# Score maxima of the odd heads by way of a bf16 copy in SBUF

### Which function is being tuned?

```python
qkv = (h @ w_qkv + b_qkv).reshape(B, N, 3, nh, hd).transpose(2, 0, 3, 1, 4)
q, k, v = (qkv[0], qkv[1], qkv[2])
attn = jax.nn.softmax(jnp.einsum('bhqd,bhkd->bhqk', q, k) * hd ** (-0.5), axis=-1)
o = jnp.einsum('bhqk,bhkd->bhqd', attn, v).transpose(0, 2, 1, 3).reshape(B, N, C)
```

### Which lines change?

Of each pair of heads the even one is reduced from PSUM as before. The odd one is copied by ScalarE as bf16 into a new SBUF tile sc, which releases its PSUM tile. Twice per unit VectorE takes four odd heads together: it takes the maximum of the two halves of each row's 256 scores, then of the halves of those 128, and reduces the 64 that are left. The two gelus of an expert are placed separately in ScalarE's order, after the second and the third third of a group. The transpose of the maxima waits for both groups of odd heads by a semaphore of their own.

```diff
+    ODD_AT = {4: (0, 4), 7: (4, 8)}
...
+        sc = sb("sc", [P, HP, NT, T], BF16)
...
+            def scores_out(u, heads):
+
+                for h in heads:
+                    if h % 2:
+                        name = ("s", u, h)
+                        written(act, name)
+                        release(nc.scalar.copy(sc[:, h // 2, :, :],
+                                               D(name)[:, :].rearrange("p (n k) -> p n k", n=NT)), name)
...
+                    for i in range(3):
+                        if u + 1 < NU:
+                            scores_out(u + 1, scores_at(u, g, i))
+                        if i >= 1 and u >= 1:
+                            for e in mlp_at(u - 1, g)[0]:
+                                hidden(u - 1, 2 * e + i - 1)
                     if g == SPREAD_AT and 2 * B <= u + 2 < NU:
                         first_parts(u + 2)
                     if g == 1 and u >= 1:
                         modulate_mlp(u - 1)
-                    if u >= 1:
-                        for e in mlp_at(u - 1, g)[0]:
-                            hidden(u - 1, e)
...
+            def odd_maxima(u, lo, hi):
+
+                for pair in range(lo, hi):
+                    used(dve, ("s", u, 2 * pair + 1))
+                n = T
+                while n > T // 4:
+                    n //= 2
+                    link(nc.vector.tensor_tensor(sc[:, lo:hi, :, 0:n], sc[:, lo:hi, :, 0:n], sc[:, lo:hi, :, n:2 * n],
+                                                 ALU.max))
+                nc.vector.tensor_reduce(nm[u % 2][:, :, HP + lo:HP + hi].rearrange("p n h -> p h n"),
+                                        sc[:, lo:hi, :, 0:n], AX.X, ALU.max, negate=True).then_inc(nm_done, 1)
...
-            for h in range(H):
+            for h in range(0, H, 2):
                 maxima(0, h)
+            odd_maxima(0, 0, HP // 2)
+            odd_maxima(0, HP // 2, HP)
...
-                            for h in scores_at(u, g, i):
+                            for h in scores_at(u, g, i)[::2]:
                                 maxima(u + 1, h)
+                            if i == 0 and g in ODD_AT:
+                                odd_maxima(u + 1, *ODD_AT[g])
...
-                used(pe, ("s", u, H - 1))
+                used(pe, ("s", u, H - 2))
+                pe.wait_ge(nm_done, 2 * (u + 1))
```

More of the change, by code:

```diff
@@ L395, in cond_sequence_kernel @@
         r1_done = sem("r1_done")
+        nm_done = sem("nm_done")
         p3_done = sem("p3_done")
@@ L832, in maxima, with hidden @@
                 release(nc.scalar.copy(nmT[:, :], D(name)[:, :].bitcast(BF16)[0:H, 0:T]), name)
-            def hidden(u, e):
+            def hidden(u, k):
                 L = u // B
[L837 to L849, removed]
+                group = hidden_chunks(L)[k]
+                name = ("g", u, k)
+                e0, c0, rows = group[0]
+                n = len(group)
+                at = experts_before(u) + e0
+                written(act, name)
+                if at == 0 and k == 0:
+                    act.wait_ge(v_out, 16)
+                if at >= 2 and c0 == 0:
+                    written(act, fc2_job(at - 2))
+                release(nc.scalar.activation(G[0:rows, at % 2, c0:c0 + n, :], A(name)[0:rows, 0:n, :],
+                                             ACT.Gelu_apprx_tanh), name)
             def modulate_mlp(u):
@@ L872, in _ @@
             used(act, ("rep", NL - 1))
+            scores_out(0, range(H))
             maxima(0)
@@ L1084, in maxima @@
                     written(dve, ("nm", u - 2))
-                release(nc.vector.tensor_reduce(nm[u % 2][:, :, h % 2 * HP + h // 2], D(name)[:, :].rearrange("p (n k) -> p n k", n=NT),
+                release(nc.vector.tensor_reduce(nm[u % 2][:, :, h // 2], D(name)[:, :].rearrange("p (n k) -> p n k", n=NT),
                                                   AX.X, ALU.max, negate=True), name)
+            def odd_maxima(u, lo, hi):
[8 more added lines that the diff above has]
+                                        sc[:, lo:hi, :, 0:n], AX.X, ALU.max, negate=True).then_inc(nm_done, 1)
             def residual(u):
```

### What does the profiler show before the change?

One profiled execution on the slowest core, in us unless ns is written; L12 is line 12 of the kernel. 1 busy time (PEld: TensorE's weight loads), 2 busy tenths in 40 slices (PEclk: granted clock), 3 DMA queues, 4 the chain that ended last, 5 costly groups with the idle time before them and its releaser, 6 DMA issues.

```text
span 748.9 us, 10996 instructions
## 1 busy us (share of the span) xinstructions
PE 534.5 (71%) x3506; PEld 324.3 (43%) x3506; DVE 485.9 (65%) x1557; ACT 258.4 (34%) x334; POOL 236.3 (32%) x574
## 2 busy tenths in 40 slices
PE   3594788636656466679678866967896768979766
PEld 2361313413323233347445534734573445656544
DVE  7526887878788787874765667377656764553421
ACT  0200212413314224246256543625462431414201
POOL 5100044455445455633323323331423330000000
PEclk9755756856757767579778976975897875766856
DMA  7234122501102011020002000200110020000000
GB/s 205 93 93 134 41 73 64 177 16 47 47 0 72 1 28 46 2 71 1 2 1 62 11 0 2 72 0 1 38 35 2 1 71 1 1 2 1 1 24 8
DMA packets 47450, 29.03 MB, mean 39 GB/s; under 512 B 6004, under 2 KB 45462, under 8 KB 47268
## 3 DMA queue, kind: packets, MB, share of 16 engines
q1 hardware_dynamic: 47394, 28.34, 13.2%
HBM read 22.28 MB, written 5.94 MB: 38 GB/s over the span
## 4 chain that ended last, share of the span: by engine, by line
PE 46%; DVE 32%; POOL 9%; issue 9%; ACT 3%; SPq 1%; DMA 1%; POOLq 0%; DVEq 0%; ACTq 0%
PE A L1766 10%; DVE nm L1085 6%; PE D L1786 5%; PE D L1575 3%; PE O L1613 3%; DVE vb L1281 3%; PE D L1700 2%; PE D L1527 2%; PE A L1771 2%; PE D L1797 2%; DVE Pt L1145 2%; PE A L1599 2%; POOL qsc L715 2%; POOL rstd L681 2%; POOL qsc L709 1%
## 5 line engine op out<-in xcount | busy, mean ns | idle before, releaser
L886 ACT ACTIVATE PT<-A 128x1024 f32<-128x1024 f32 x96 | 98.2, 1023 | 148.5 <-PE A L1599 148.3
L1085 DVE TENSOR_REDUCE nm<-D 128x2 bf16<-128x512 f32 x192 | 123.7, 688 | 22.2 <-PE D L1575 21.1
L709 POOL TENSOR_TENSOR qsc<-qsc,phalf 64x1 f32<-64x1 f32 x64 | 36.6, 573 | 226.5 <-DVE qsc L1282 226.5
L1766 PE MATMUL A<-h2T,W 128*128 128x256 f32 (+1 forms) x240 | 99.0, 508 | 1.6 <-ACT h2F L859 1.2
L1575 PE MATMUL D<-KS,QS 54*128 54x256 bf16 x384 | 45.7, 320 | 73.5 <-DVE nm L1085 63.7
L1613 PE MATMUL O<-PT,V 128*32 128x256 f32 x768 | 66.1, 467 | 6.8 <-DVE ob L1110 5.6
L1786 PE MATMUL D<-W,G 128*128 128x144 f32 (+1 forms) x480 | 69.5, 298 | 1.3 <-ACT G L848 1.3
L1786 PEld LDWEIGHTS D<-W,G 128*128 128x128 f32 (+1 forms) x480 | 64.7, 200 | 7.8 <-issue 5.3
L681 POOL TENSOR_TENSOR rstd<-ve,mhalf 128x2 f32<-128x2 f32 x24 | 16.8, 698 | 138.3 <-DVE ve L1007 138.3
L1575 PEld LDWEIGHTS D<-KS,QS 54*128 54x128 bf16 x384 | 14.6, 100 | 102.0 <-issue 56.3
L1766 PEld LDWEIGHTS A<-h2T,W 128*128 128x128 f32 (+1 forms) x240 | 45.9, 239 | 27.1 <-issue 23.4
(11 more groups left out here) (261 smaller groups left out, 996.0 us busy)
## 6 DMA issues: line engine op xcount, KB each, us to landing
parts_scratch<-parts SPq DMA_DIRECT2D x36, 144.0 KB
QS<-parts_scratch SPq DMA_DIRECT2D x144, 36.0 KB
KS<-parts_scratch SPq DMA_DIRECT2D x144, 36.0 KB
W<-in_L_cond_w_dram SPq DMA_DIRECT2D x10, 288.0 KB
gates<-gates_scratch SPq DMA_DIRECT2D x3, 576.0 KB, 5.4
W<-in_L_cond_W_dram SPq DMA_DIRECT2D x1, 1134.0 KB
WF<-in_L_cond_w_dram SPq DMA_DIRECT2D x5, 216.0 KB
x<-in_x_dram SPq DMA_DIRECT2D x4, 144.0 KB, 2.5
```

The costliest lines, as they stand in the source:

```text
L709: link(nc.gpsimd.tensor_tensor(norm, qsc[:, 0:1], phalf[0:DR, :], ALU.pow))
L886: release(nc.scalar.activation(PT[:, n % NPT, :, :], A(name)[:, :, :], ACT.Exp, scale=SCALE), name)
L1085: release(nc.vector.tensor_reduce(nm[u % 2][:, :, h % 2 * HP + h // 2], D(name)[:, :].rearrange("p (n k) -> p n k", n=NT), AX.X, ALU.max, ...
L1766: mm(o, W1[L][:, e, c * P:c * P + rows], h2T[:, :], start=True, stop=False)
```

### How fast was the old version?

| what | value |
|---|---|
| median of 3 runs | 750.8 us (750.77 to 750.99) |
| the profiled execution | 750.62 us, span 748.9 us |
| TensorE busy | 534.5 us (71%) |
| VectorE busy | 485.9 us (65%) |
| ScalarE busy | 258.4 us (34%) |
| GpSimd busy | 236.3 us (32%) |

### What was expected?

The chain that ended last was put 46% on TensorE, 32% on VectorE and 3% on ScalarE. From 750.8 us, 6 for relief and 5 for draining came off and 4 for later transposes on: about 744, range 729 to 758 us.

### Faster or slower?

Run time went down by 1.7%.

The kernel after takes 736.6 us (median of 4 runs, 733.77 to 740.56) where the kernel before takes 750.8 us: a ratio of 0.983 with a 95% interval of 0.9805 to 0.9856. The profiled execution took 740.56 us, the slowest of its four, with a span of 738.8 us (from the first to the last record); the profiled one of before took 750.62 us, with a span of 748.9 us.

What follows compares the result with a forecast made beforehand.

Steps and rivals of the forecast that it cites:

- VectorE's relief: Maxima of the scores: 66 us removed from VectorE, 47 us added, 19 us net off, a third on the chain: 6 us gained.
- The rate of the halvings: VectorE's groups of four odd heads: at the f32-to-bf16 cast's rate about 2.0 us each, at the f32 rate at most 2.7.
- The rival to the prediction: Halvings at f32 rate save VectorE almost nothing, ScalarE's copies hold score buffers and gelus longer: about 758 us; slower by over 0.2%: 0.29.
- Draining a pair by two engines: TensorE's waits for score buffers: a pair drained in 0.69 us instead of 1.38, a quarter of 34 waits, 5 us gained.
- The later transposes: Last head pair, before the transpose of the maxima: second halvings cost up to 2.0 us in each of 11 units, 4 us counted.
- The sum of what was foreseen: Whole kernel: 750.8 - 6 - 5 + 4, about 744 us.
- ScalarE's 56 us of copies: ScalarE's odd-head copies: 96 of some 0.58 us, 56 us on an engine that the chain hardly touches.

### Why was the prediction right, and for the wrong reason?

The prediction was 744 us, in a range of 729 to 758 us; the kernel took 736.6 us. The direction was right by luck, since the main cause was not in the sum, and what was in it came to nothing in sum. A unit, below, is the work of one layer and batch entry; there are 12.

- **The main cause.** The kernel became faster because the change also moved two gelus of one group ahead of the copies of the first bf16 parts of the normalised q and k in ScalarE's order (`hidden` ahead of `first_parts` in the diff). With that exchange alone the kernel took 735.5 us against 750.8 before and 736.6 after the whole change; with all of the change but that exchange it took 751.1 us. Before, ScalarE stood up to 6.9 us in its order for VectorE, 26.5 us in all, with gelus behind it that did not need the result. TensorE then lacked a PSUM tile that the gelus had to empty, four times and 9.8 us in all; those four waits stood in both kernels with the gelus late and in none of the five with the gelus early. In unit 6 the stall took 2.77 us, the matmuls behind it ran at a granted clock of 0.50 for 5.87 us, and the two together made the unit 5.8 us longer. The three units with both kinds of work became 13.7 us shorter together by the exchange alone. The prediction gave the new place of the gelus no term. The rows for it, waits of 26.5 us on ScalarE and of 9.8 us on TensorE, were in the trace of before; ScalarE's 3% of the chain spoke against looking there, but more than half of the cost in unit 6 stood on TensorE, as slow matmuls after the stall.

- **VectorE's relief** was forecast as 19 us off its busy time, a third of it on the path, 6 us. Measured: 15.3 us off. With the gelus early and the odd heads' maxima read from half of the scores, 24.6 us were taken off VectorE and the time fell by 6.7 us, a share of 0.27. By that share the change's relief is worth about 4 us (an estimate), so the term was of the right size. One place where it worked shows in the traces: TensorE's 12.2 us of waits for VectorE's maxima ahead of the matmuls that weigh the experts, in units 6 to 8, were gone after the change, and were there again, with 13.5 us, when the copies were kept and the halvings left out.

- **The rate of the halvings** was taken to be that of the cast, 2.0 us for a group, and not that of a two-operand f32 operation. A group took 1.81 us; a maximum of 1,024 bf16 elements took 0.683 us where an operation of 512 elements to f32 took 0.682. The rival to the prediction, halvings at the f32 rate and copies that hold buffers and gelus longer, failed in its first part by this; its 758 us follows if the 0.58 us of a copy is counted once in each of 12 units, 7 us, and not once for each stage, as it also says. The last step, the reduction, gained nothing from bf16 in SBUF: 0.694 us for 512 elements against 0.691 from f32 in PSUM. The Trainium skill, VectorE: DVE Perf Modes, section The perf-mode tier table (the rule you actually need), gives `tensor_reduce` the same basic mode, 1x, for bf16 in SBUF, fp32 in SBUF and any PSUM operand; the trace agrees with those two numbers.

- **Draining a pair by two engines** was to bring 5 us (by its own working, a quarter of 34 waits at 0.69 us, 5.9). The wait of TensorE for score tiles fell from 63.7 to 56.2 us. Most of it stayed, and with half of each odd head's reading left out it still stood at 58.1 us. After the change the rows name the even heads' maxima alone as what TensorE waits for there, which suggests that it mostly waits for VectorE to come to the even tile in its order. That those 7.5 us shortened the kernel is not shown. Against them stands a new wait of TensorE, 8.0 us in units 6 to 8, for tiles that ScalarE's copies had not yet emptied.

- **The later transposes** were counted as 4 us. The wait of TensorE ahead of the transpose rose from 12.8 to 35.1 us, and the first five units became 7.7 us longer in all. Between the last even maximum and the transpose VectorE had not only the halvings and their reduction (1.8 us), which the prediction had counted, but ahead of them also four steps that split the next input into bf16 parts (1.7 us), which it had not. With the last odd head reduced straight from PSUM and the other halvings one group earlier these units took 9.9 us less than after the change, and the wait was 16.7 us. This term was mis-sized, about by half. How much of the loss is the split and how much the halvings was not tried, and it is uneven: the wait was 4.5 us in unit 2 too, which became only 0.2 us longer.

- **The sum of what was foreseen** was 7 us gained. All of the change but the order of the gelus measured 1.0022 of before (0.999 to 1.0054), so these terms cancelled: 6.2 us lost in units 0 to 4 and 1.2 us ahead of them, about 4 us won in units 6 to 8 and about 5 us from unit 9 on, in the profiled executions. Relief stands on one side, later transposes and ScalarE's 56 us of copies on the other. How that splits between the last two is open: with the copies and no halvings the kernel took 749.2 us, but VectorE then stood 15.4 us for copies, a wait that the change itself does not have. The whole time with the last head direct (734.4 us) does not differ from that of after (736.6 us) by more than their intervals.

### What carries over to other kernels?

When a diff adds work to an engine with a program of its own, read how it re-orders what was there, since an instruction that waits in order holds back everything behind it, needed or not. Look for such waits even on an engine with a small share of the chain: its cost can stand elsewhere, here as TensorE's stall and the low clock after it. Measure what such a wait holds back, not only its length: here it was 8.5 us in one kernel and 26.5 us in another, with the same stall behind it. And run the incidental part of a change alone before the gain is given to the part that it is named for; here a move of two lines brought as much as the whole change.

### What did the runs show of the hardware?

A stretch in which TensorE was busy for 1.07 of 3.83 us was followed by 5.87 us at a granted clock of 0.50, so that a stall of 2.77 us took the unit 5.8 us in all (66.5 us, 60.7 without it). Ten 128x144 f32 matmuls took 2.61 us at that clock and 1.39 us at 1.00. A bf16 maximum of two SBUF operands takes 0.683 us for 1,024 elements a partition and 0.433 us for 512, so 0.49 ns for each further element (an estimate from the two). A reduction of 512 elements took 0.694 us from bf16 in SBUF and 0.691 us from f32 in PSUM.
